# Attention on eight cores: values of two key tiles, their sums and single projection products in turn behind the scores; LN3's column sums on VectorE

## The edit

Scores keep their place. Behind an odd step's scores stand the values of two key tiles, behind an even step's the sums of those two tiles and then at most one further product: half a merge (passes 1 to 7), or one of the eight products of a projection. PT has five buffers. The sums and the normalisation are two functions of VectorE, and the projection of the pass before is evicted ahead of them. The column sums of LN3 for tiles 0 to 10 are a reduction on VectorE over the transposed tile; those of 11 to 15 stay with TensorE.

```diff
@@ -471,7 +471,8 @@
 
     wpf = kb("wpf", [128, CH * D], F32, 4)
     Wp = kb("Wp", [128, CH * D], BF16, 74)
-    PT = [kb("PT%d" % i, [128, 2 * QBL], BF16, 122 + 2 * i) for i in range(4)]
+    PT = [kb("PT%d" % i, [128, 2 * QBL], BF16, o) for i, o in enumerate((122, 124, 126, 128, 206))]
+    NPT = len(PT)
     rec = [kb("rec%d" % i, [128, QBL], F32, 202 + 2 * i) for i in range(2)]
     ApT_sb = kb("ApT_sb", [8, D], BF16, 70)
     Bp_sb = kb("Bp_sb", [8, D], BF16, 72)
@@ -728,7 +729,8 @@
             elif what == "ap3":
                 t, = of
                 act.wait_ge(sem("n2rs"), NSL + t // 2 - 5)
-                act.wait_ge(sem("gs"), NT + t - 1)
+                if t > 12:
+                    act.wait_ge(sem("gs"), NT + t - 12)
                 wait_xt(act, t - 2, "f2")
                 act.activation(xn3[t % 2][:], xr[slot(t)][:], AF.Identity, bias=one(nmr, t), scale=one(rs, t)
                                ).then_inc(sem("f2ap"), 1)
@@ -900,11 +902,13 @@
                 dve.tensor_tensor(V, V, PS[0:128, 1024 * i:1024 * (i + 1)], ALU.subtract).then_inc(sem(f + "vd"), 1)
             elif what == "gs":
                 t, = of
-                dve.wait_ge(sem("gs"), 2 * NT)
+                dve.wait_ge(sem("gs"), NT + 5)
                 dve.tensor_copy(gcs[:, t * CH:NT * CH], PS[0:128, STB + t * CH:STB + NT * CH])
             elif what == "proj":
                 gi, = of
                 dve_proj(dve, gi, L2B[gi % 2])
+                if gi % 2 == 1:
+                    dve_ln3(dve, gi // 2)
             elif what == "tq":
                 dve.wait_ge(sem("f1uv"), 6 * NSL)
                 for i in range(2):
@@ -1286,17 +1290,13 @@
         dve.wait_ge(sem("bound"), BD_BC)
         dve.tensor_copy(biasP[:], PS[0:128, LOWB:LOWB + H // 2]).then_inc(sem("bound"), 1)
 
-    TASK = 10
-    PARTS = {8: (0, 1, 2, 3), 12: (4, 5, 6, 7)}
-    PARTS_LAST = {4: (0, 1, 2, 3), 8: (4, 5, 6, 7)}
+    MERGE = {8: 0, 12: 1}
+    ONE = {4: (0,), 6: (1,), 8: (2,), 10: (3,), 12: (4,), 14: (5,), 16: (6,), 18: (7,)}
+    ONE_LAST = {4: (0,), 6: (1,), 8: (2,), 10: (3,), 12: (4, 5), 14: (6, 7)}
 
     def slot(t):
 
         return t % 3 if t < 14 else t - 11
-
-    def parts(pp):
-
-        return PARTS_LAST if pp == NPP - 1 else PARTS
 
     def pv_bank(pp):
         return 2048 + 1024 * (pp % 2)
@@ -1307,15 +1307,14 @@
 
     def gs_of(pp):
 
-        return (pp - 11) // 2 if pp >= 11 and pp % 2 == 1 else None
-
-    def pe_merge(pe, kc):
-
-        for half in range(2):
-            o = free_bank(kc) + 512 * half
-            pe.wait_ge(sem("ap"), 32)
-            pe.matmul(PS[0:128, o:o + 512], ApT_sb[0:8, kc * 128:(kc + 1) * 128],
-                      Bp_sb[0:8, half * 512:(half + 1) * 512], start=True, stop=True).then_inc(sem("wb_mm"), 1)
+        return 10 if pp == NPP - 1 else (pp - 12) // 2 if pp >= 12 and pp % 2 == 0 else None
+
+    def pe_merge(pe, kc, half):
+
+        o = free_bank(kc) + 512 * half
+        pe.wait_ge(sem("ap"), 32)
+        pe.matmul(PS[0:128, o:o + 512], ApT_sb[0:8, kc * 128:(kc + 1) * 128],
+                  Bp_sb[0:8, half * 512:(half + 1) * 512], start=True, stop=True).then_inc(sem("wb_mm"), 1)
 
     def dve_merge(dve, kc):
         dve.wait_ge(sem("wpf%d" % (kc // 2)), 16)
@@ -1346,24 +1345,72 @@
         dve.wait_ge(sem("p_mm"), gi + 1)
         dve.drain()
         dve.tensor_tensor(part, PS[0:128, o:o + 512], part, ALU.add).then_inc(sem("p_ev"), 1)
-        if half == 1:
-            dve.drain()
-            dve_stats(dve, x, mv, t)
-        if half == 1 and t < 12:
+
+    def dve_ln3(dve, t):
+
+        x = xr[slot(t)]
+        dve.drain()
+        dve_stats(dve, x, mv, t)
+        if t < 12:
             dve_rstd1(dve, mv, rs, t)
             if t >= 2:
-                dve.wait_ge(sem("gs"), NT + t - 1)
                 wait_xt(dve, t - 2, "f2")
             dve.drain()
             dve.tensor_scalar(xn3[t % 2][:], x[:], mv[:, 2 * t:2 * t + 1], one(rs, t), ALU.subtract, ALU.mult
                               ).then_inc(sem("f2ap"), 1)
 
+    def pe_values(pe, pp, kt):
+
+        p, o = pp % CH, pv_bank(pp)
+        if kt == 0:
+            if pp >= 2:
+                pe.wait_ge(sem("t_norm"), pp - 1)
+            if 1 <= pp <= 8:
+                pe.wait_ge(sem("wb"), 2 * pp)
+        for k in (kt, kt + 1):
+            for h in range(2):
+                v = k * D + (2 * p + h) * 64
+                pe.matmul(PS[64 * h:64 * h + 64, o:o + QBL], vals[:, v:v + 64],
+                          PT[(pp * KT + k) % NPT][:, h * QBL:(h + 1) * QBL], start=(k == 0), stop=(k == KT - 1),
+                          tile_position=(0, 64 * h))
+
+    def pe_sums(pe, pp, kt):
+
+        o = pv_bank(pp)
+        if kt == 0 and pp >= 9:
+            pe.wait_ge(sem("p_ev"), pp - 8)
+        for i in range(4):
+            h = i % 2
+            mm = pe.matmul(PS[32 * i:32 * i + 32, o + 512:o + 512 + QBL], ones_c[:, 0:32],
+                           PT[(pp * KT + kt + i // 2) % NPT][:, h * QBL:(h + 1) * QBL],
+                           start=(kt == 0), stop=(kt == KT - 2), tile_position=(0, 32 * i))
+        if kt == KT - 2:
+            mm.then_inc(sem("t_pv"), 1)
+
+    def pe_one(pe, pp, n):
+
+        if pp < CH:
+            if n in MERGE:
+                if pp:
+                    pe.wait_ge(sem("t_norm"), pp)
+                pe_merge(pe, pp, MERGE[n])
+            return
+        parts = (ONE_LAST if pp == NPP - 1 else ONE).get(n, ())
+        if 0 in parts:
+            pe.wait_ge(sem("t_sum"), pp)
+            if pp == CH:
+                pe.wait_ge(sem("wb"), 2 * CH)
+        if CH - 1 in parts:
+            pe.wait_ge(sem("t_norm"), pp)
+        if parts:
+            pe_proj(pe, pp - CH, free_bank(pp) + 512, parts)
+
     def pe_attn(pe):
         pe.wait_ge(sem("ev"), 24 * NQB)
         pe.wait_ge(sem("bound"), BD_BIAS)
-        for g in range(NPP * KT + 2):
+        for g in range(NPP * KT + 3):
             if g >= 2:
-                pe.wait_ge(sem("t_exp"), g - 1)
+                pe.wait_ge(sem("t_exp"), min(g - 1, NPP * KT))
             if g < NPP * KT:
                 pp, kt = divmod(g, KT)
                 qb, p = divmod(pp, CH)
@@ -1375,45 +1422,12 @@
                                    QB[qb][64 * h:64 * h + 64, p * QBL:(p + 1) * QBL],
                                    start=True, stop=True, tile_position=(64 * h, 0))
                 mm.then_inc(sem("t_st"), 1)
-            if g < 2:
-                continue
-            pp, kt = divmod(g - 2, KT)
-            p = pp % CH
-            if kt == 0:
-                if pp >= 2:
-                    pe.wait_ge(sem("t_norm"), pp - 1)
-                if 1 <= pp <= 8:
-                    pe.wait_ge(sem("wb"), 2 * pp)
-                if pp and gs_of(pp - 1) is not None:
-                    pe.wait_ge(sem("gcv"), gs_of(pp - 1) + 1)
-            o = pv_bank(pp)
-            for h in range(2):
-                v = kt * D + (2 * p + h) * 64
-                pe.matmul(PS[64 * h:64 * h + 64, o:o + QBL], vals[:, v:v + 64],
-                          PT[(g - 2) % 4][:, h * QBL:(h + 1) * QBL], start=(kt == 0), stop=(kt == KT - 1),
-                          tile_position=(0, 64 * h))
-            if kt == 1 and pp >= 9:
-                pe.wait_ge(sem("p_ev"), pp - 8)
-            if kt % 2 == 1:
-                for i in range(4):
-                    h = i % 2
-                    mm = pe.matmul(PS[32 * i:32 * i + 32, o + 512:o + 512 + QBL], ones_c[:, 0:32],
-                                   PT[(g - 3 + i // 2) % 4][:, h * QBL:(h + 1) * QBL],
-                                   start=(kt == 1), stop=(kt == KT - 1), tile_position=(0, 32 * i))
-            if kt == KT - 1:
-                mm.then_inc(sem("t_pv"), 1)
-            if kt == TASK and pp:
-                pe.wait_ge(sem("t_norm"), pp)
-            if kt == TASK and pp < CH:
-                pe_merge(pe, pp)
-            if kt == TASK and gs_of(pp) is not None:
-                pe.wait_ge(sem("f2ap"), gs_of(pp) + 1)
-                pe_gs(pe, xn3[gs_of(pp) % 2], free_bank(pp))
-            if pp >= CH and kt in parts(pp):
-                pe.wait_ge(sem("t_sum"), pp)
-                if pp == CH:
-                    pe.wait_ge(sem("wb"), 2 * CH)
-                pe_proj(pe, pp - CH, free_bank(pp) + 512, parts(pp)[kt])
+            if g >= 3 and g % 2 == 1:
+                pe_values(pe, *divmod(g - 3, KT))
+            if g >= 4 and g % 2 == 0:
+                pe_sums(pe, *divmod(g - 4, KT))
+                pp, n = divmod(g - 4, KT)
+                pe_one(pe, pp, n + 4)
 
     def act_attn(act):
         act.wait_ge(sem("bound"), BD_BIAS)
@@ -1422,16 +1436,19 @@
             p = pp % CH
             s0 = 1024 * (g % 2)
             act.wait_ge(sem("t_st"), g + 1)
-            act.activation(PT[g % 4][:], PS[0:128, s0:s0 + 1024], AF.Exp, bias=biasP[:, p:p + 1], scale=0.125
```

(31 more changed lines are left out.)

## What the kernel has to compute

```python
x = x + 0.5 * ffn(layernorm(x))
x = x + attn(layernorm(x))
x = x + 0.5 * ffn(layernorm(x))
# attn: qkv = h @ Wqkv + b + (h @ A) @ B * 2; softmax(q k^T / 8) v; then the same form of projection
# ffn: a global net on the mean over the tokens of layernorm(x), and three cycles of
#      out = out + coupling(out, global) * twist(out)
```

## Where the time went without the edit

| | |
|---|---|
| time, median of 3 runs | 1370.7 us (1367.8 to 1372.35) |
| profiled execution | time 1367.6 us, span of the slowest core 1366.0 us |
| spans of the eight cores | 1357.6 to 1366.0 us |
| mean granted TensorE clock | 0.954 to 0.960 |
| busy share of the span | PE 86%, PEld 40%, DVE 58%, ACT 66%, POOL 9% |
| first exp to last exp begun | 547.0 to 1084.3 us |

### One profiled run, no edit

The page is one execution under the profiler, slowest core; times in us unless marked ns, Lnnn a source line. Parts: engine busy times, 40 slices in busy tenths (PEclk is TensorE's granted clock), DMA queues, the critical chain, the costliest instruction groups (busy, mean ns, idle before and its releaser), DMA issues.

```text
span 1366.0 us, 22995 instructions; the slowest of 8 cores (1357.6 to 1366.0 us)
## 1 busy us (share of the span) xinstructions
PE 1175.0 (86%) x7682; PEld 548.5 (40%) x7682; DVE 786.0 (58%) x1366; ACT 899.0 (66%) x1161; POOL 127.4 (9%) x157
## 2 busy tenths in 40 slices
PE   3578778888898999888899999999998979799984
PEld 1245545544343443222223323333332335566663
DVE  5664879846204201255556666666765674588884
ACT  2454456554334132999999999999998824566654
POOL 3100011112101000000100000000000200001101
PEclk9778989989899999999999999999999999999997
DMA  9995368987803000300101131113110356355843
GB/s 189 199 134 120 78 139 140 154 139 110 184 0 62 1 0 4 152 1 1 47 12 44 44 55 59 40 40 56 54 41 23 89 98 145 72 124 131 179 109 123
DMA packets 178273, 115.85 MB, mean 85 GB/s; under 512 B 144096, under 2 KB 158176, under 8 KB 177648
## 3 DMA queue, kind: packets, MB, share of 16 engines
q1 hardware_dynamic: 152016, 58.23, 22.8%
q0 software_dynamic: 26144, 56.15, 17.9%
HBM read 68.79 MB, written 25.17 MB: 69 GB/s over the span
## 4 chain that ended last, share of the span: by engine, by line
PE 46%; ACT 23%; issue 10%; DMA 7%; DVE 6%; DVEq 4%; SPq 2%; POOL 0%; ACTq 0%; POOLq 0%
ACT PT L1425 19%; PE PS L642 9%; PE PS L1176 8%; PE PS L603 5%; DMA f1hT<-f1hb 5%; PE PS L1373 4%; PE PS L1189 4%; PE PS L1334 4%; PE PS L1392 4%; PE PS L653 2%; PE PS L1400 2%; DMA f1xl<-xs 2%; SPq L1072 2%; DMA f2hT<-f2hb 1%; PE PS L1201 1%
## 5 line engine op out<-in xcount | busy, mean ns | idle before, releaser
L1425 ACT ACTIVATE PT<-PS,biasP 128x1024 bf16<-128x1024 f32 x512 | 520.3, 1160 | 19.3 <-PE PS L1373 19.3
L1373 PE MATMUL PS<-Q,K 64*128 64x512 bf16 x1024 | 201.1, 383 | 45.2 <-ACT PT L1425 39.9
L1392 PE MATMUL PS<-PT,vals 128*64 128x512 bf16 x1024 | 209.0, 405 | 0.6 <-ACT PT L1425 0.6
L1373 PEld LDWEIGHTS PS<-Q,K 64*128 64x128 bf16 x1024 | 57.6, 92 | 178.3 <-issue 178.1
L642 PE MATMUL PS<-f1hT,wcn 128*128 128x256 bf16 x768 | 102.5, 299 | 20.6 <-DMA f1hT<-f1hb 17.8
L1436 DVE RECIPROCAL rec<-rec 64x512 f32<-64x512 f32 x32 | 107.0, 3345 | 3.3 <-issue 0.4
L1392 PEld LDWEIGHTS PS<-PT,vals 128*64 128x64 bf16 x1024 | 56.1, 106 | 117.4 <-issue 117.4
L1400 PE MATMUL PS<-PT,ones_c 128*32 128x512 bf16 x1024 | 102.6, 391 | 0.0
L642 PEld LDWEIGHTS PS<-f1hT,wcn 128*128 128x128 bf16 x768 | 80.5, 107 | 39.3 <-issue 22.6
L642 PE MATMUL PS<-f2hT,wcn 128*128 128x256 bf16 x768 | 91.1, 279 | 4.2 <-DMA f2hT<-f2hb 3.4
L1440 DVE TENSOR_TENSOR Q<-PS,rec 32x512 bf16<-32x512 f32 x128 | 87.9, 687 | 3.7
(11 more groups left out here) (240 smaller groups left out, 1623.5 us busy)
## 6 DMA issues: line engine op xcount, KB each, us to landing
f1xl<-xs POOLq DMA_DIRECT2D x22, 512.0 KB, 10.8
x1d<-f1xl POOLq DMA_DIRECT2D x16, 512.0 KB, 6.1
xr<-x1d SPq DMA_DIRECT2D x16, 512.0 KB, 3.5
x2d<-xr SPq DMA_DIRECT2D x16, 512.0 KB, 3.2
f2xl<-x2d POOLq DMA_DIRECT2D x16, 512.0 KB, 4.8
y<-f2xl POOLq DMA_DIRECT2D x16, 512.0 KB, 3.8
wpf<-Wpj SPq DMA_DIRECT2D x4, 1024.0 KB, 9.7
f1wcn<-cw POOLq DMA_DIRECT2D x2, 1024.0 KB, 17.4
```

The lines of the kernel that those rows point to most:

```text
L1373: mm = pe.matmul(PS[0:128, s0 + 512 * h:s0 + 512 * h + QBL], KB[kt // 4][64 * h:64 * h + 64, ko:ko + 128], QB[qb][64 * h:64 * h + 64, p * ...
L1392: pe.matmul(PS[64 * h:64 * h + 64, o:o + QBL], vals[:, v:v + 64], PT[(g - 2) % 4][:, h * QBL:(h + 1) * QBL], start=(kt == 0), stop=(kt == ...
L1425: act.activation(PT[g % 4][:], PS[0:128, s0:s0 + 1024], AF.Exp, bias=biasP[:, p:p + 1], scale=0.125).then_inc(sem("t_exp"), 1)
```

## Forecast, written ahead of the run

The prediction took the attention to be bound by ScalarE's 512 exps (520.3 us busy, 19.3 us idle). Its terms, -19.3 + 11 + 8 + 1.5 + 3.4 = +4.6 us, gave 1375 us, range 1365 to 1385.

## On the chip

Run time went up by 1.9%.

The kernel with the change takes 1396.36 us (median, 1392.67 to 1399.26), the kernel before 1371.08 us (median of four): the ratio is 1.0194, 95% interval 1.0175 to 1.0212. The profiled execution has a span of 1396.3 us on its slowest core (core 3), 30.3 us more than the slowest core before (core 7).

What follows compares the result with a forecast made beforehand.

Steps and rivals of the forecast that it cites:

- The gain: Attention: ScalarE idles 19.3 us waiting for scores, some 13 us from groups of four projection products; all taken as removed.
- the new waits of the projection passes: Projection passes: 8 us for sums that must be read first, 1.5 us once for VectorE's fuller even passes.
- The wait for the read sums: Projection's first product: eviction, copy and addition make about 2.4 us, 0.35 us beyond free lateness in 23 passes, 8 us.
- VectorE's work of one fuller pass: VectorE's fuller even passes in the attention: about 1.5 us lost once, where the weights are prepared.
- The merge's wait: Merge 6.1 us behind the last sums needs output taking 7.9 us: about 1.5 us in each of 7 passes, 11 us.
- The attention's end: LN3 of tile 11 (5.0 us) moves behind the last normalisation, which starts 1.6 us earlier; next stage waits, costing 3.4 us.

## Review

### Why the prediction had the direction and missed the size

The forecast was 1375 us, 4.6 us slower than before, in a range up to 1385; measured were 1396.36 us against 1371.08, ratio 1.0194. The main cause of the measured outcome is the early merge: in seven passes TensorE waits 2.1 to 2.2 us for the normalised output, its granted clock is at 1.2 GHz behind each wait, and passes 1 to 7 take 143.6 us in place of 112.6 (slowest cores; 141.6 to 143.6 over the eight). With the merges put four and two steps later, and nothing else, these passes took 112.3 us.

- The gain: all 19.3 us of ScalarE's idle time were to go, and the new waits of the projection passes were to cost 8 + 1.5 us, 9.8 us net. Passes 8 to 31 became 9.6 us shorter, but that agreement is in part luck: gain and cost were both too small. In passes 1 to 7 of the kernel before, where ScalarE never waited, an exp follows the last after 1.005 us (112.6 / 112). At that pace passes 8 to 31 would take 384.9 us to the start of their last exp (383 such steps); they took 408.1 before and 398.5 after, so the loss went from 23.2 to 13.6 us. Of the 9.6 us, 3.9 come from pass 28 alone (20.5 to 16.6 us), where TensorE had waited at key tile 10 for a late normalisation; the new order does not wait there. Which part of the change gave the rest no run separates.
- The wait for the read sums was forecast at 0.35 us in 23 passes, 8 us, from VectorE's eviction, copy and addition at 0.69 us each. It came where it was forecast: TensorE waits 0.79 us and ScalarE 0.44. By the length of a pass, 16.63 against 16.08 us, it costs 0.55 us, 12.6 us in all. VectorE's work of one fuller pass was forecast at 1.5 us once; pass 21 took 0.9 us more than its neighbours, on two cores 2.2.
- The merge's wait was found where it is, from a normalisation of 7.9 us against six exps of 6.1 us, and it was priced at its own length, 1.5 us in each of 7 passes, 11 us. This is the step that failed. With nine useless products in the wait, the clock stayed at its upper level and the waits alone cost 13 us, near the forecast; without these products the passes lost 31 us, 18 us of it behind the waits, at the lower clock. In the kernel before, with the merge alone moved to key tile 5, the whole time became 1397.11 us: the loss needs nothing of the new order.
- The attention's end was forecast at 3.4 us for LN3 moved behind the normalisation; the stage behind the last exp became 8.9 us longer (281.7 to 290.6 us, medians of the cores). TensorE's wait there ends 3.9 us later, near the forecast; left out was that its next 16 products take 5.95 us instead of 3.61, at the lower clock, 2.3 us more. With the merges late and 24 useless products in that wait they took 3.61 us again. The other 2.7 us stay open; with the same code at the end the stage's length differed by 5.9 us between two runs.

The trace of the kernel before already held the price. In pass 28 VectorE was late once, and TensorE waited (timeline of the kernel before, core 7):

```profile
1029.18 0.43 PE L1373 MATMUL PS<-Q,K 64*128 64x512 bf16 x2 [2.31 <-DVE Q L1440]
...
1029.54 0.64 PE L1392 MATMUL PS<-PT,vals 128*64 128x512 bf16 x2
1029.71 1.11 ACT L1425 ACTIVATE PT<-PS,biasP 128x1024 bf16<-128x1024 f32 x1 [1.93 <-PE PS L1373]
1030.11 0.62 PE L1400 MATMUL PS<-PT,ones_c 128*32 128x512 bf16 x4
```

The values behind that wait take 0.64 us where they take 0.41 elsewhere, the sums 0.62 where they take 0.40, and the pass took 20.5 us, its neighbours 16.8 to 17.0. All eight cores show it (20.5 to 21.6 us). One such pass, 3.6 us, times seven is 25 us, close to the 31 measured; the prediction counted it only as idle time to be won.

The Trainium skill, page "TensorE: Matmul & The Clock Gate", section "HAM oscillation — how this bites in real kernels", tells of a loop in which a wait for a transfer in every tile throttles TensorE anew each time, so that the cost is paid per tile and not once. This case agrees: seven merges, seven falls of the clock, 20.5 us a pass (143.6 / 7) in place of 16.1.

Without the early waits the new order is worth about half a per cent: with late merges, products in the end's wait and LN3 back ahead of the sums, the kernel took 1364.07 us, ratio 0.9946 (0.9912 to 0.9981).

### What to carry to other kernels

Where TensorE feeds another engine with little to spare, price a new wait twice: its own length, and the work behind it at the lower clock for as long as the trace shows one to last (here 13 us and 18 us). Look in the trace of the kernel before for a single wait of TensorE like the one to come, and read the durations of the matmuls right behind it: they tell what it costs where the clock falls. One wait does not settle it: here the clock fell behind a wait of 2.31 us inside the attention on all eight cores, behind one of 2.46 us at its end on two. A task that needs another engine's result costs nothing if it stands where the result has long been there (112.3 us for the seven passes with late merges, 112.6 before), and products without use are a quick test for the clock.

### What the runs showed of the hardware that was not expected

- At waits of 2.1 to 2.2 us in passes 1 to 7 the granted clock went to 1.2 GHz each time: its mean over 112 us of these passes was 0.80, and 0.86 in the old order with the early merge. Behind a wait of 2.46 us at the attention's end in the kernel before it stayed at the upper level on six of eight cores (16 products in 3.61 us) and fell on two (5.07 us on one of them).
- TensorE 3% less busy (96.85 against 99.62 us of 112) kept a clock of 1.00.
- Two key tiles of values in a row take TensorE 0.62 us as one group of four, two single groups 0.41 us each, from the first start to the last end in the timelines.
